# First choices of layer 1 in six rounds instead of four, second choices ranked on bounded logits ahead of the softmax

## What was changed

Layer 1's first choices are taken in rounds of 8, 8, 4, 4, 4 and 4 tiles. The masks keep their layout of eight tiles, so a round of four uses half of each expert's stretch. The fifth round's counts go to another PSUM buffer. The second choice is taken on the logits, less their maximum, bounded below at -87, and with the first choice's entry forced to the bound, so it no longer needs the softmax. The exponential moves behind the second choice's row numbers on DVE, and on ACT behind the shared expert's third group. The additions of the shared expert's results (`add1`) and the splits of the features are placed anew around this.

```diff
+        round_tiles = [RT] * (NT // RT - 2) + [G] * (2 * RT // G)
+        first_tiles = [sum(round_tiles[:r]) for r in range(len(round_tiles))]
+        NR1 = len(round_tiles)
+        last_groups = [(i0 + n) // G - 1 for i0, n in zip(first_tiles, round_tiles)]
+        def round_of(a, r):
+            i0 = first_tiles[r]
+            quarter = a[:, i0 // RT * RT * E1:(i0 // RT + 1) * RT * E1].rearrange("p (e i) -> p e i", i=RT)
+            return quarter[:, :, i0 % RT:i0 % RT + round_tiles[r]]
# GpSimd
-                    if k == 0 and t % RT == 0:
-                        pool.wait_ge(slots1, t // RT + 1)
-                        pool.wait_ge(b_tk, (t + RT) // G)
+                    if k == 0 and t in first_tiles:
+                        r = first_tiles.index(t)
+                        pool.wait_ge(slots1, r + 1)
+                        pool.wait_ge(b_tk, (t + round_tiles[r]) // G)
# ACT
-            eng.wait_ge(ex_in, 1)
-            sc.activation(t1[:, 0:NT * E1], t1[:, 0:NT * E1], ACT.Exp).then_inc(ex_out, 1)
-            eng.preload_act_table(ACT.Silu)
             for n in range(1, NG):
                 shared1_silu(n)
+                if n == 2:
+                    eng.wait_ge(ex_in, 1)
+                    sc.activation(t1[:, 0:NT * E1], t1[:, 0:NT * E1], ACT.Exp).then_inc(ex_out, 1)
+                    eng.preload_act_table(ACT.Silu)
# DVE, in the loop over n
-                if (n - 3) * G % RT == 0 and n > 3:
-                    first_slots((n - 3) * G // RT - 1)
+                if n - 4 in last_groups[:-2]:
+                    first_slots(last_groups.index(n - 4))
...
+                if n == NG + 2:
+                    first_slots(NR1 - 2)
                 if n >= 3:
...
-                    if (m + 1) * G % RT == 0:
+                    if (m + 1) * G in first_tiles[1:] + [NT]:
                         dve.wait_ge(b_lc, m + 1)
-                        first_choices((m + 1) * G // RT - 1)
+                        first_choices((first_tiles[1:] + [NT]).index((m + 1) * G))
# DVE, after the loop
+            split_features(1)
+            first_slots(NR1 - 1)
+            link(v.tensor_tensor(te(t1[:, 0:WE], E1), te(lg[:, 0:WE], E1), bc(m1[:, :].unsqueeze(2), L3), ALU.subtract))
+            link(v.tensor_scalar(rie(t2[:, 0:WE]), parts(mask[:, 0:WE]), FLOOR, None, ALU.mult))
+            link(v.scalar_tensor_tensor(out=t2[:, 0:WE], in0=t1[:, 0:WE], scalar=FLOOR, in1=t2[:, 0:WE],
+                                        op0=ALU.max, op1=ALU.min))
+            first_max(t2, E1, t1, by_t(mask[:, WE:2 * WE], NT), 0, NT)
...             # scan, then the row numbers of the second choices, as before
+            split_features(2)
             link(v.tensor_reduce(m1[:, :], te(lg[:, 0:WE], E1), AX.X, ALU.max))
             v.tensor_tensor(te(t1[:, 0:WE], E1), te(lg[:, 0:WE], E1), bc(m1[:, :].unsqueeze(2), L3),
                             ALU.subtract).then_inc(ex_in, 1)
-            first_slots(NT // RT - 1)
-            split_features(1)
-            split_features(2)
+            for n in range(2):
+                add1(n)
+                split_features(n + 3)
             dve.wait_ge(ex_out, 1)
             link(v.tensor_reduce(m1[:, :], te(t1[:, 0:WE], E1), AX.X, ALU.add))
             link(v.reciprocal(m1[:, :], m1[:, :]))
             link(v.tensor_tensor(te(lg[:, 0:WE], E1), te(t1[:, 0:WE], E1), bc(m1[:, :].unsqueeze(2), L3), ALU.mult))
-            link(v.tensor_scalar(rie(t2[:, 0:WE]), parts(mask[:, 0:WE]), -1.0, 1.0, ALU.mult, ALU.add))
-            link(v.tensor_tensor(t2[:, 0:WE], lg[:, 0:WE], t2[:, 0:WE], ALU.mult))
-            first_max(t2, E1, t1, by_t(mask[:, WE:2 * WE], NT), 0, NT)
...             # scan, row numbers
-            for n in range(3):
-                add1(n)
-                split_features(n + 3)
+            add1(2)
+            split_features(5)
# PE
-                        if i == 2 and (n - 3) * G % RT == 0 and n > 3:
-                            rank1((n - 3) * G // RT - 1)
+                        if i == 2 and n - 4 in last_groups[:-2]:
+                            rank1(last_groups.index(n - 4))
...
+                if n == NG + 2:
+                    rank1(NR1 - 2)
                 if n >= 3:
...
-            rank1(NT // RT - 1)
+            rank1(NR1 - 1)
+            pe.wait_ge(b_rk, NR1 - 1)
             shared1_down(0, 0)
-            shared1_up(1, 1)
+            shared1_up(1, 1, range(C1 // 2))
             pe.wait_ge(b_tk, NG)
-            pe.wait_ge(mk1, NT // RT + 1)
+            pe.wait_ge(mk1, NR1 + 1)
             ...         # counts of the second choices
+            shared1_up(1, 1, range(C1 // 2, C1))
```

More of the change, by code:

```diff
@@ L65, in adaln_moe_two_layers @@
     TINY = 1.1920929e-07
+    FLOOR = -87.0
     NT = T // P
@@ L364, in residual @@
             ops.tensor_tensor(a, a, y0g[n % 4][:, :, :], ALU.add).then_inc(x1_done, 1)
+        round_tiles = [RT] * (NT // RT - 2) + [G] * (2 * RT // G)
+        first_tiles = [sum(round_tiles[:r]) for r in range(len(round_tiles))]
+        NR1 = len(round_tiles)
+        last_groups = [(i0 + n) // G - 1 for i0, n in zip(first_tiles, round_tiles)]
+        assert RT == 2 * G and NG == 8
+        def round_of(a, r):
+            i0 = first_tiles[r]
+            quarter = a[:, i0 // RT * RT * E1:(i0 // RT + 1) * RT * E1].rearrange("p (e i) -> p e i", i=RT)
+            return quarter[:, :, i0 % RT:i0 % RT + round_tiles[r]]
         def split_rounds(n):
@@ L564, in _ @@
                 for t in range(NT):
-                    if k == 0 and t % RT == 0:
-                        pool.wait_ge(slots1, t // RT + 1)
-                        pool.wait_ge(b_tk, (t + RT) // G)
+                    if k == 0 and t in first_tiles:
+                        r = first_tiles.index(t)
+                        pool.wait_ge(slots1, r + 1)
+                        pool.wait_ge(b_tk, (t + round_tiles[r]) // G)
                     if k == 1 and t == 0:
-                        pool.wait_ge(slots1, NT // RT + 1)
+                        pool.wait_ge(slots1, NR1 + 1)
                     gp.indirect_dma_start(rows1, bass.IndirectOffsetOnAxis(ap=slot[:, k, t:t + 1], axis=0),
@@ L993, in _ @@
             L3 = [P, NT, E1]
[L995 to L1008, removed]
             def first_choices(r):
-                cols = slice(r * RT * E1, (r + 1) * RT * E1)
-                first_max(lg, E1, t2, by_t(mask[:, cols], RT), r * RT, RT)
+                i0 = first_tiles[r]
+                cols = slice(i0 // RT * RT * E1, (i0 // RT + 1) * RT * E1)
+                first_max(lg, E1, t2, round_of(mask, r).rearrange("p e i -> p i e"), i0, round_tiles[r])
                 link(v.tensor_tensor_scan(seen[:, cols], rst1[:, 0:E1 * RT], mask[:, cols], 0.0, ALU.mult, ALU.add))
@@ L1016, in first_slots @@
             def first_slots(r):
+                i0, n = first_tiles[r], round_tiles[r]
                 dve.wait_ge(pe_rank1, r + 1)
-                last = et(seen[:, r * RT * E1:(r + 1) * RT * E1], RT)[:, :, RT - 1]
+                last = round_of(seen, r)[:, :, n - 1]
                 if r == 0:
                     link(v.tensor_copy(before[:, :], last))
-                else:
+                elif (i0 + n) % RT == 0:
                     link(v.tensor_tensor(before[:, :], before[:, :], last, ALU.add))
-                choice_slots(0, r * RT, RT, PS[7][:, WE:WE + RT * E1])
+                pos = et(PS[4][:, 0:n * E1] if i0 + n == NT - G else PS[7][:, WE:WE + n * E1], n)
+                link(v.scalar_tensor_tensor(out=round_of(keep, r), in0=pos, scalar=float(CAP), in1=round_of(mask, r),
+                                            op0=ALU.is_lt, op1=ALU.mult))
+                link(v.tensor_tensor(round_of(t3, r), pos, bc(baseE[:, :].unsqueeze(2), [P, E1, n]), ALU.add))
+                v.engine_nop().then_inc(b_rk, 1)
+                link(v.tensor_tensor(round_of(t3, r), round_of(t3, r), round_of(keep, r), ALU.mult))
+                link(v.tensor_reduce(slotF[:, 0, i0:i0 + n], round_of(t3, r).rearrange("p e i -> p i e"), AX.X, ALU.add))
+                v.tensor_scalar(slot[:, 0, i0:i0 + n], slotF[:, 0, i0:i0 + n], float(DROP), None,
+                                ALU.add).then_inc(slots1, 1)
             def x1_low(n):
@@ L1098, in add1 @@
                 v.tensor_tensor(a, a, bc(sb2[:, :].unsqueeze(1), [P, G, H]), ALU.add).then_inc(s_ac, 1)
+            split_features(1)
+            first_slots(NR1 - 1)
+            parts = lambda a: a.rearrange("p (r e i) -> p r i e", e=E1, i=RT)
+            rie = lambda a: a.rearrange("p (r i e) -> p r i e", e=E1, i=RT)
+            link(v.tensor_tensor(te(t1[:, 0:WE], E1), te(lg[:, 0:WE], E1), bc(m1[:, :].unsqueeze(2), L3), ALU.subtract))
[3 more added lines that the diff above has]
+            first_max(t2, E1, t1, by_t(mask[:, WE:2 * WE], NT), 0, NT)
+            link(v.tensor_tensor_scan(seen[:, WE:2 * WE], rstL[:, :], mask[:, WE:2 * WE], 0.0, ALU.mult, ALU.add))
+            v.engine_nop().then_inc(mk1, 1)
```

(53 more changed lines are left out.)

## The program it belongs to

```python
logits = x @ router_w                              # [4096, 8]
gates = softmax(logits)
idx1 = argmax(gates);                  mask1 = one_hot(idx1)
idx2 = argmax(gates * (1.0 - mask1));  mask2 = one_hot(idx2)
pos1 = cumsum(mask1, axis=0) - mask1
mask1 = mask1 * (pos1 < capacity)                  # capacity 1280
pos2 = cumsum(mask2, axis=0) - mask2 + sum(mask1, axis=0)
mask2 = mask2 * (pos2 < capacity)
g1, g2 = sum(gates * mask1), sum(gates * mask2)    # then divided by g1 + g2
y = combine(g1, g2, expert(dispatch(x)))           # rows by expert and position
out = y + 0.1 * (silu(x @ sw1 + sb1) @ sw2 + sb2)
```

## Baseline

| | |
|---|---|
| time, median of 3 | 520.14 us |
| the profiled execution's own time | 520.84 us |
| its span | 518.9 us |
| PE (TensorE) busy | 444.6 us, 86% |
| DVE (VectorE) busy | 249.5 us, 48% |
| ACT (ScalarE) busy | 252.7 us, 49% |
| POOL (GpSimd) busy | 234.3 us, 45% |
| scatter of layer 1's rows (L570) | 64 issues, 997 ns each busy |

### One profiled run, no edit

How to read it: one execution, slowest core, us unless ns; L and a number is a source line. 1 busy time by engine, 2 the same in 40 slices (tenths; PEclk the granted TensorE clock), 3 DMA queues, 4 the chain that set the end, 5 groups by cost and what they waited for, 6 DMA issues and landing times.

```text
span 518.9 us, 10032 instructions
## 1 busy us (share of the span) xinstructions
PE 444.6 (86%) x3126; PEld 383.2 (74%) x3127; DVE 249.5 (48%) x776; ACT 252.7 (49%) x580; POOL 234.3 (45%) x255
## 2 busy tenths in 40 slices
PE   5799788989999989999997899739999999999700
PEld 3688665567777775787876699739999999999700
DVE  1145558856566664255687845303233323332146
ACT  2356662236666653456457334205556555565334
POOL 2006545205555563200646777731565556555600
PEclk8899989999999999999997899959999999999955
DMA  9999981102222214300101111141234333431179
GB/s 235 359 359 342 366 262 41 43 10 78 76 75 73 57 23 142 112 1 1 43 26 42 47 53 46 49 104 42 78 99 143 108 80 110 116 79 31 40 201 287
DMA packets 66129, 58.12 MB, mean 112 GB/s; under 512 B 9484, under 2 KB 53151, under 8 KB 66098
## 3 DMA queue, kind: packets, MB, share of 16 engines
q1 hardware_dynamic: 58402, 44.12, 29.2%
q0 software_dynamic: 7168, 12.56, 7.4%
q10 hardware_dynamic: 528, 1.05, 0.7%
HBM read 30.35 MB, written 29.59 MB: 116 GB/s over the span
## 4 chain that ended last, share of the span: by engine, by line
PE 67%; issue 9%; DVE 8%; POOL 6%; DMA 5%; ACT 3%; SPq 0%; POOLq 0%; DVEq 0%; ACTq 0%
PE PS L1541 14%; PE PS L1207 8%; PE PS L1264 7%; POOL rows L570 5%; PE PS L1465 4%; PE PS L1531 4%; PE PS L1529 4%; PE PS L1530 4%; PE PS L1344 3%; PE PS L1296 3%; PE PS L1305 2%; PE PS L1329 2%; PE PS L1331 2%; PE PS L1330 2%; PE PS L1450 2%
## 5 line engine op out<-in xcount | busy, mean ns | idle before, releaser
L588 POOL DMA_INDIRECT back<-grp_y,grp_i x80 | 79.5, 994 | 72.7 <-DVE grp_y L1164 60.1
L570 POOL DMA_INDIRECT rows<-disp,slot x64 | 63.8, 997 | 65.5 <-DVE slot L1007 46.2
L1541 PE MATMUL PS<-w2r,act 128*128 128x128 f32 x640 | 77.7, 275 | 0.0
L1541 PEld LDWEIGHTS PS<-w2r,act 128*128 128x128 f32 x640 | 74.7, 192 | 0.0
L548 POOL DMA_INDIRECT back<-act,blk_i x48 | 46.9, 976 | 54.2 <-DVE act L960 34.1
L743 ACT ACTIVATE act<-PS,b1r 128x256 f32<-128x256 f32 x160 | 62.8, 475 | 14.6 <-PE PS L1531 14.6
L1164 DVE TENSOR_TENSOR grp_y<-PS,b2r 128x256 f32<-128x256 f32 x40 | 17.0, 425 | 89.7 <-PE PS L1541 84.6
L537 POOL DMA_INDIRECT rows<-disp,slot x32 | 32.0, 1001 | 58.1 <-issue 48.5
L598 ACT ACTIVATE xh<-PS 128x256 fp32r<-128x256 f32 (+1 forms) x48 | 20.1, 419 | 68.5 <-PE PS L1207 68.5
L1529 PE MATMUL PS<-xh,w1h 128*128 128x256 f32 x160 | 48.3, 302 | 0.0
L1531 PE MATMUL PS<-xh,w1l 128*128 128x256 f32 x160 | 45.2, 283 | 0.0
(11 more groups left out here) (237 smaller groups left out, 938.2 us busy)
## 6 DMA issues: line engine op xcount, KB each, us to landing
rows<-zrow SPq DMA_DIRECT2D x32, 260.0 KB, 4.5
grp_x<-rows SPq DMA_DIRECT2D x40, 130.0 KB, 2.4
w_raw<-in_f_gate_up SPq DMA_DIRECT2D x8, 512.0 KB, 9.8
back<-zrow SPq DMA_DIRECT2D x8, 512.0 KB, 7.4
back<-back SPq DMA_DIRECT2D x16, 256.0 KB, 5.1
blk_x<-rows SPq DMA_DIRECT2D x48, 65.0 KB, 1.9
acc<-in_x SPq DMA_DIRECT2D x8, 256.0 KB, 5.6
y0g<-back SPq DMA_DIRECT2D x8, 256.0 KB, 3.1
```

The costliest lines, as they stand in the source:

```text
L570: gp.indirect_dma_start(rows1, bass.IndirectOffsetOnAxis(ap=slot[:, k, t:t + 1], axis=0), disp[:, t, :], None, bounds_check=E1 * CAP - 1, ...
L588: gp.indirect_dma_start(back1, bass.IndirectOffsetOnAxis(ap=grp_i[v % NX][:, u:u + 1], axis=0), grp_y[k][:, u, :], None, bounds_check=last ...
L1541: last = mm(PS[5 + k][:, u * P:(u + 1) * P], act[k][:, c, u * P:(u + 1) * P], w2r[e][:, c, :], start=c == 0, stop=c == C1 - 1)
```

## Measured

The kernel needs nearly the same time, 0.41% less.

The changed kernel takes 517.28 us (median of 22 runs, 514.53 to 523.62) against 519.75 us (22 runs, 515.93 to 523.83). The ratio is 0.9959, with a 95% interval of 0.994 to 0.9977. That is 2.1 us faster. The ratio leaves out the changed kernel's slowest run, which counts as a slow one, so it is not the quotient of the two medians. The interval speaks for these runs; the experiments show that two sets of one program can differ by as much.

The account below looks back on a forecast made before the run. GpSimd's scatters were taken to bound the kernel where the change acts. Closing the 2.58 us hole, with 2.0 us of it kept, gave 520.1 - 2.0 = 518.1 us; predicted 518.0 us, between 515.4 and 520.2.

Parts of the forecast that it names:

- Scatters bound the stretch, the experts wait for the last one.: GpSimd's scatters, one every 1.29 us, bound the kernel where the change acts; the experts' first load waits for the last.
- From 274 us on the train has one hole, of 2.58 us.: Scatter train: only one hole, 2.58 us before the scatter at 277.78, spent waiting for the third round's row numbers.
- The third round's row numbers at 272.4, 23.7 us after the first scatter.: Third round of four tiles: row numbers near 272.4, before GpSimd is free at 275.5, so the hole closes.
- About 1.5 us of marking and 1.2 us of row numbers for each small round.: DVE, loop's last steps: two more rounds, each about 1.5 us of marking and 1.2 us of row numbers.
- Both parts are needed.: Smaller rounds close the 2.58 us hole; the second choice, without the softmax wait, has row numbers near 297.7.
- The second choices start 0.5 us late, so 2.0 of 2.58 us stay.: Second choices: row numbers near 297.7, wanted at about 297.4; start about 297.9 instead of 299.89, keeping 2.0 us.
- PE's clock might stay up ahead of the last shared group.: Possible addition: with less PE idle time the last shared group's 6.08 us would fall towards 3.7 us.
- the count stops PE in the middle of a group: PE, loop's last steps: the first-choice count now stops PE in the middle of a group; no size given.
- The strongest way to a slower kernel: Longer DVE chain brings second choices' row numbers 5 us later, near 303; scatters end 3 us later than before, 523 us.

## Afterwards

### Why the prediction was right

The prediction was 518.0 us, 2.1 us below a time before of 520.14, against a measured 517.28 us; the ratio of 0.9959 is 2.1 us off 519.75. The main cause is the one it named, as far as the traces show it. GpSimd's 64 scatters to DRAM bound this stretch, and the smaller third round lets them run on where they stood for 2.58 us. In an ordinary execution the idle time in the train fell from 28.60 and 28.66 us (two traces of before) to 26.41 us, and the train from 92.53 and 93.10 to 91.04 us, while all that follows the last scatter kept its 177 to 178 us. That the whole measured gain is this hole is not shown. The trace of the changed kernel's slowest execution has the hole at another tile and a train as long as before (92.89 us). And with four rounds kept and only the second choice bounded, a kernel whose traces have the hole, one set of runs gave the same ratio, 0.9955, and a second set, on another chip, 0.9998. So the agreement to 0.1 us in the gain may be luck in part, for the scatter of the sets is larger. Point by point:

- *Scatters bound the stretch, the experts wait for the last one.* Right. With the softmax again ahead of the second choices and the six rounds kept, the train was 3.0 and 2.4 us longer than in two traces of before, and the measured time 2.6 us.
- *From 274 us on the train has one hole, of 2.58 us.* Nearly right: two waits of 0.8 us, for a small operation of GpSimd's own between the scatters, stand there too and stayed. 0.30 of the 2.58 us is the ordinary distance between scatters, but the scatter that waited took 1.36 instead of 0.97 us, so the hole cost 2.7 us in all.
- *The third round's row numbers at 272.4, 23.7 us after the first scatter.* Right: in the changed kernel's second trace they were written by 270.70, 23.5 us after it, and the scatter that needed them started at 274.09 without a wait.
- *About 1.5 us of marking and 1.2 us of row numbers for each small round.* Right, and shown by these rows of DVE in that trace (marking, then row numbers):

```profile
274.93 0.19 DVE L824 TENSOR_REDUCE m<-lg 128x4 f32<-128x32 f32 x1
275.15 0.19 DVE L825 TENSOR_TENSOR t<-lg,m 128x32 f32<-128x32 f32 x1
...
275.83 0.30 DVE L828 TENSOR_TENSOR mask<-t,m 128x32 bf16<-128x32 f32 x1
276.16 0.29 DVE L1014 TENSOR_TENSOR_SCAN seen<-rst,mask 128x64 bf16<-128x64 f32 x1
...
277.05 0.19 DVE L1026 SCALAR_TENSOR_TENSOR keep<-PS,mask 128x32 f32<-128x32 f32 x1
277.28 0.19 DVE L1028 TENSOR_TENSOR t<-PS,baseE 128x32 f32<-128x32 f32 x1
...
277.98 0.17 DVE L1032 TENSOR_SCALAR slot<-slotF 128x4 int32<-128x4 f32 x1
```

  Marking took 1.52 us (274.93 to 276.45), the row numbers 1.10 us (277.05 to 278.15). On four tiles most of these operations take 0.19 us; on eight tiles, in the same trace, they took 0.22 to 0.23. The one that writes the mask went from 0.44 to 0.30 us:

```profile
258.78 0.23 DVE L825 TENSOR_TENSOR t<-lg,m 128x64 f32<-128x64 f32 x1
...
259.55 0.44 DVE L828 TENSOR_TENSOR mask<-t,m 128x64 bf16<-128x64 f32 x1
```

  So halving the round saves little per operation. The Trainium skill, page "VectorE: DVE Perf Modes", section on the TRN2 errata, says that VectorE operations that read SBUF run slower than their specification by a fixed cost per instruction, not by a constant factor. The marking rows, 0.19 us for 32 columns and 0.23 for 64, agree with a large fixed part.
- *Both parts are needed.* The sum counted on both. The traces show it for both, the times only for the bounded second choice. With four rounds and the bounded second choice the hole is there (2.57 and 2.55 us in two traces) but its two sets of runs disagree: ratio 0.9955 (0.9922 to 0.9988), as fast as the full change, and 0.9998 (0.9969 to 1.0026) on another chip, level with before. With six rounds and the softmax first the kernel is slower than before, ratio 1.005 (1.0017 to 1.0084), since the second choices' row numbers come late and leave a hole of 3.48 us.
- *The second choices start 0.5 us late, so 2.0 of 2.58 us stay.* Right in size in two traces, nearly nothing in a third. In the ordinary execution their row numbers were written at 295.32 and the scatter started at 296.12, 0.80 us later, as every scatter does that waits for its row numbers. The distance to the scatter before it was 0.35 us against the ordinary 0.30, so the numbers came just in time:

```profile
294.73 1.04 POOL L584 DMA_INDIRECT rows<-disp,slot  x1 [0.30 <-issue]
295.14 0.18 DVE L1137 TENSOR_SCALAR slot<-slotF 128x32 int32<-128x32 f32 x1
296.12 1.11 POOL L584 DMA_INDIRECT rows<-disp,slot  x1 [0.35 <-issue]
```

  The slowest execution of the changed kernel and the kernel with PE's third count moved behind the group's matmuls have 0.80 and 0.81 us there, a wait of 0.5 us as forecast. The chain of the second choice took 8.75 us (286.57 to 295.32) where 9.1 was counted and 8.6 measured before.

  The ordinary execution closed 2.2 us of idle time, yet its train is only 1.5 us shorter than in the first trace of before. The difference lies mostly in the scatters themselves, whose busy times add up to 64.6 us in that trace against 63.8 in the first trace of before. A second trace of before has 64.5, so variation between executions is enough to explain it, and no price of the change shows.
- *PE's clock might stay up ahead of the last shared group.* It did not. The idle time fell as foreseen, from 11.76 to 6.69 us (4.08 in the slowest execution), but the group took 5.50 and 5.97 us, against 6.08 before and 3.73 at the full clock, 2.4 GHz. It was named as a possible addition and was not in the sum.
- *What the prediction did not price: the clock in the loop's last steps.* That the count stops PE in the middle of a group was foreseen, but not the fall of the clock behind it. PE stands for 1.6 to 1.7 us until DVE has marked the third round, and in both traces of the changed kernel the granted clock halves behind it. These are the third and the fourth count on PE in the ordinary execution, then in the slowest:

```profile
268.37 0.19 PE L1429 MATMUL PS<-mask,tri 128*128 128x32 bf16 x1 [1.63 <-DVEq L1015]
...
276.57 0.19 PE L1429 MATMUL PS<-mask,tri 128*128 128x32 bf16 x1
```

```profile
272.36 0.21 PE L1429 MATMUL PS<-mask,tri 128*128 128x32 bf16 x1 [1.70 <-DVEq L1015]
...
282.98 0.19 PE L1429 MATMUL PS<-mask,tri 128*128 128x32 bf16 x1
```

  These are PE's stretches of 2 us in the ordinary execution of the changed kernel (length, busy and instructions, granted clock, share and GB/s of DMA):

```profile
266.00:268.00 2.00, 0.74 (x7) 1.00 0.15 48
268.00:270.00 2.00, 1.63 (x11) 0.67 0.17 52
270.00:272.00 2.00, 2.00 (x12) 0.50 0.20 67
272.00:274.00 2.00, 1.93 (x15) 0.98 0.11 33
```

  and these in its slowest execution:

```profile
270.00:272.00 2.00, 0.66 (x6) 0.99 0.20 65
272.00:274.00 2.00, 1.64 (x10) 0.50 0.11 35
...
280.00:282.00 2.00, 2.00 (x6) 0.50 0.15 42
282.00:284.00 2.00, 1.70 (x12) 0.95 0.20 67
```

  From the third round's count to the fourth's it took 8.2 us in the one (268.37 to 276.57) and 10.6 us in the other (272.36 to 282.98). So the fourth round's row numbers came too late and the hole of 2.58 us opened again at tile 20. The two traces are of one program, and the clock's level, 2.4 GHz or 1.2, is the difference that they show there: PE runs the same matmuls between the two counts, without a wait in either. The row numbers came 33.4 us after the first scatter instead of 30.9. That the clock opened the hole is read from one trace and was not tested by an experiment. The kernel with six rounds and the softmax first stood for the same 1.63 us, and there the clock fell only some 5 us later, after a further wait of 1.06 us; its fourth row numbers came at 31.7 us. The Trainium skill, page "TensorE: Matmul & The Clock Gate", section "What's actually happening", says that the low clock is the default, that activity lifts it, and that the point of the change moves between runs of one kernel; the two traces agree, with some 3 and 10 us at the low level after the same idle time. How often the hole opens again was not counted, for only two executions of the changed kernel were traced. The mean granted clock is on record for every run, though. Of 34 runs of the changed kernel three lie below 0.94, at 0.934 to 0.937, and they are its three longest (521.29, 521.67 and 523.62 us, the last the traced one); of 70 runs of the kernel before none does.
- *The strongest way to a slower kernel*, row numbers of the second choices 5 us later than counted and 523 us, did not happen. It is close to what the kernel with six rounds and the softmax first does: they come 52.5 us after the first scatter instead of 48.1, and the time is 522.47 us.

### What to carry to other kernels

Where a serial train of transfers bounds a stage, list its holes first, since their sum bounds what an earlier supply can bring: here the change went for one hole of 2.58 us, and 2.1 us were gained, while one of 6.69 us ahead of the second round stayed in every kernel. A finer round brings its first result earlier and its last one later, so check the last consumer's deadline as well: without the shorter second-choice chain the same rounds made the kernel 2.6 us slower than before. For a gain of 0.4% cut each trace at the points where the change begins and ends to act, and compare those pieces, for the ratio to before of two sets of one program differed by as much (0.9955 and 0.9998, on two chips).

### What the runs showed of the hardware that was not expected

- The time from the start to the first scatter of layer 1 varied from 245.81 to 251.16 us over eight traces in which that part of the program is the same. Most of it has arisen by the last scatter of layer 0, which started at these times in the slowest execution of the changed kernel and in the second trace of the kernel with four rounds and the bounded second choice:

```profile
97.30 0.98 POOL L550 DMA_INDIRECT rows<-disp,slot  x1 [0.30 <-issue]
```

```profile
91.86 0.98 POOL L550 DMA_INDIRECT rows<-disp,slot  x1 [0.30 <-issue]
```

- A scatter that has to wait for its row numbers starts about 0.8 us after they are written. It took 1.36 to 1.37 us instead of 0.97 at tiles 16 and 20, but 0.97 us at tile 8, after 6.69 us of waiting. Before, tile 16's numbers were written by 276.98 and the scatter started at 277.78; with six rounds and the softmax first by 299.89, and it started at 300.69. In a run of scatters without a wait the next one mostly starts 0.30 us after the end of the last.
- After PE had idled only 6.69 and 4.08 us the last shared group still ran slow, at 5.50 and 5.97 us against 3.73, about as slow as after 11.76 us (6.08). In all three the granted clock had fallen from 2.4 to 1.2 GHz before the wait was over.
